# Sierpinski attention in a fused transformer: blocks of 16 keys in two score planes, products in 32x64 and 64x32 tiles

**Profile.** How to read it: one execution, slowest core, us unless ns; L and a number is a source line. 1 busy time by engine, 2 the same in 40 slices (tenths; PEclk the granted TensorE clock), 3 DMA queues, 4 the chain that set the end, 5 groups by cost and what they waited for, 6 DMA issues and landing times.

```text
span 3628.4 us, 161866 instructions
## 1 busy us (share of the span) xinstructions
PE 3057.8 (84%) x67516; PEld 2011.5 (55%) x67516; DVE 2606.6 (72%) x9159; ACT 1679.1 (46%) x1969; POOL 1335.2 (37%) x2047
## 2 busy tenths in 40 slices
PE   4798888889889888888888888888988988975699
PEld 1656655655555565565565665565565566553233
DVE  3877777786786787786787777778678778754544
ACT  3445454454454464554454545445445445435222
POOL 3424434533533532542542443353353354230000
PEclk8899999998999999999899999999889999987899
DMA  2101101110100100110110110110010010020000
GB/s 78 27 18 39 29 18 38 37 30 18 39 28 19 40 27 19 38 30 17 38 29 17 39 35 13 36 38 29 18 39 28 19 40 29 18 77 12 3 9 12
DMA packets 91118, 105.93 MB, mean 29 GB/s; under 512 B 64880, under 2 KB 68208, under 8 KB 90400
## 3 DMA queue, kind: packets, MB, share of 16 engines
q1 hardware_dynamic: 86944, 82.95, 8.2%
q10 hardware_dynamic: 3456, 12.58, 0.9%
HBM read 53.53 MB, written 29.36 MB: 23 GB/s over the span
## 4 chain that ended last, share of the span: by engine, by line
PE 63%; DVE 16%; issue 11%; ACT 9%; DMA 1%; SPq 0%; DVEq 0%; ACTq 0%
PE acc L648 23%; PE ring L606 15%; PE acc L557 5%; DVE red L1026 5%; PE ring L574 4%; ACT score L847 3%; PE acc L563 3%; DVE score L1075 2%; PE acc L738 2%; PE ring L727 2%; PE ring L728 2%; DVE q_t L1026 1%; PE red L668 1%; DVE res L928 1%; PE ring L622 1%
## 5 line engine op out<-in xcount | busy, mean ns | idle before, releaser
L648 PE MATMUL acc<-score,diag 32*32 32x128 f32 (+6 forms) x37440 | 939.4, 254 | 199.3 <-issue 167.9
L648 PEld LDWEIGHTS acc<-score,diag 32*32 32x32 f32 x37440 | 817.0, 137 | 348.3 <-issue 313.6
L606 PE MATMUL ring<-k_t,diag 32*32 32x64 f32 (+5 forms) x26688 | 900.1, 288 | 117.4 <-ACT score L847 63.6
L1026 DVE TENSOR_TENSOR red<-red,score 128x32 f32<-128x32 f32 (+5 forms) x2520 | 759.8, 301 | 265.1 <-ACT score L847 204.1
L1264 POOL TENSOR_TENSOR q_t<-q_t,score 128x64 f32<-128x64 f32 (+4 forms) x1728 | 860.5, 498 | 135.5 <-POOL q_t L1264 0.2
L606 PEld LDWEIGHTS ring<-k_t,diag 32*32 32x32 f32 x26688 | 630.1, 136 | 452.3 <-issue 391.5
L847 ACT ACTIVATE score<-ring 128x1024 f32<-128x1024 f32 (+3 forms) x456 | 419.7, 937 | 564.3 <-PE ring L606 564.3
L1075 DVE TENSOR_TENSOR score<-red,score 128x64 f32<-128x64 f32 (+6 forms) x3312 | 655.0, 273 | 0.8
L865 ACT ACTIVATE score<-score 128x1024 f32<-128x1024 f32 (+3 forms) x456 | 420.1, 967 | 93.2 <-DVE score L1075 92.6
L1239 POOL TENSOR_TENSOR n_t<-n_t 128x512 f32<-128x512 f32 x240 | 293.9, 1224 | 455.9 <-DMA v_scratch<-n_t 438.9
L1093 DVE TENSOR_TENSOR red<-red,score 128x64 f32<-128x64 f32 (+5 forms) x1536 | 387.3, 252 | 57.0 <-ACT score L865 1.8
(11 more groups left out here) (186 smaller groups left out, 2674.8 us busy)
## 6 DMA issues: line engine op xcount, KB each, us to landing
wb_s<-in_wb SPq DMA_DIRECT2D x24, 581.0 KB, 5.6
h_in<-h_scratch SPq DMA_DIRECT2D x24, 512.0 KB, 5.5
diag<-gl SPq DMA_DIRECT2D x768, 16.0 KB
v_scratch<-n_t SPq DMA_DIRECT2D x24, 512.0 KB, 4.4
diag<-v_scratch SPq DMA_DIRECT2D x768, 16.0 KB
h_scratch<-att ACTq DMA_DIRECT2D x24, 512.0 KB, 6.2
wa_s<-in_wa SPq DMA_DIRECT2D x24, 193.5 KB, 5.8
score<-in_x_t SPq DMA_DIRECT2D x8, 512.0 KB, 6.1
```

What stands on the lines that cost most here:

```text
L606: last = mm(view_block(dst[p, c:c + n], rs), diag[p, KEYS_AT[jh], p, jr], view_queries(k_t[p, :], rs), start=True, stop=True)
L648: last = mm(view_queries(acc[p, :], rs), diag[p, VALS_AT[jh], p, jr], view_block(score[p, col + off:col + off + n], rs), start=(j == 0), s ...
L1026: V.tensor_tensor(r, r, s, ALU.max).then_inc(s_max, 1)
```

**Old kernel.**

- median of 3 runs: 3631.6 us (3627.34 to 3641.57)
- the profiled execution: 3630.26 us, span 3628.4 us
- TensorE matmul busy: 3057.8 us (84%), 67,516 instructions
- VectorE busy: 2606.6 us (72%), 9,159 instructions
- ScalarE busy: 1679.1 us (46%), 1,969 instructions
- GpSimd busy: 1335.2 us (37%), 2,047 instructions
- granted TensorE clock, mean: 0.919 of full speed
- chain that ended last, by engine: PE 63%, DVE 16%, issue 11%, ACT 9%

**Reference program.**

```python
smask = ((i[:, None] & i[None, :]) == 0)          # 3^10 = 59049 of 1024^2 pairs
def layer(h, p):
    q, k, v = (split_heads(h @ w + b) for w, b in ((wq, bq), (wk, bk), (wv, bv)))
    scores = jnp.einsum('bhqd,bhkd->bhqk', q, k) * scale
    scores = scores * smask
    a = jax.nn.softmax(scores, axis=-1)
    att = merge_heads(jnp.einsum('bhqk,bhkd->bhqd', a, v)) @ wo + bo
    h = _ln(h + att, g1, be1)
    ff = jax.nn.gelu(h @ w1 + b1, approximate=False) @ w2 + b2
    return _ln(h + ff, g2, be2), None
...
h = _layernorm(x) * (1 + ca) + sa
x = x + ga * attention_stack(h)                    # the six layers
h = _layernorm(x) * (1 + cb) + sb
x = x + gb * moe(h)                                # 16 experts, top 4, and a shared one
```

**Modification.** Blocks have 16 tokens, of which there are 64, and the 16 heads are parted into two sides of 8 heads; a side is one plane of 128 partitions (8 heads x 16 keys). Each side has 16 x 3^6 = 11,664 columns, both together 23,328. A score product is a 32x64 tile (32 rows of heads' dimensions, 64 outputs) and a value product a 64x32 tile; both come four to a block. The blocks are ordered in three sets by the top bit of key block and query block: (0, 1), (0, 0), (1, 0), of 8 units each, so 24 units. The row maxima of the queries with top bit 1 are known after the first set. VectorE goes through the maxima and through its sums side by side in turn (192 and 64 instructions for an iteration, where there were 137 and 64), through the shift in 114 instructions (138); GpSimd sums the first two sets, VectorE the third. The division by the sums of an iteration moves into the score stage of the next one, the projections of the next iteration end earlier, and the second half of the feed-forward part goes into the gap between the stages.

```diff
-LO = 8
-BITS = 7
+LO = 16
+BITS = 6
...
+LOWS = BLOCKS // 2
+SETS = ((0, 1), (0, 0), (1, 0))
+SIDES = 2
+SIDE_HEADS = HEADS // SIDES
...
+def block_cols(low):
+    return LO << (BITS - 1 - bin(low).count("1"))
...
+def merged(dims):
+    out = []
+    for stride, n in dims:
+        if out and out[-1][0] == stride * n:
+            out[-1] = [stride, out[-1][1] * n]
+        else:
+            out.append([stride, n])
+    return out
+def query_dims(low):
+    return merged([[LO << k, 2] for k in range(BITS - 2, -1, -1) if not low >> k & 1] + [[1, LO]])
+def view(ap, first, dims):
+    return bass.AP(ap.tensor, ap.offset + first, [list(ap.ap[0])] + [list(d) for d in dims])
+def flat_like(ap, first, dims):
+    out, stride = [], 1
+    for _, n in reversed(dims):
+        out.insert(0, [stride, n])
+        stride *= n
+    return view(ap, first, out)
...
+PACKED = packing()
+SET_UNITS = len(PACKED)
+UNITS = [[(g, low, col) for low, col in mixed(unit)] for g in range(len(SETS)) for unit in PACKED]
+SUNITS = len(UNITS)
+UNIT_COLS = [sum(block_cols(low) for _, low, _ in unit) for unit in UNITS]
+UNIT = SIDES * HALF
+LAST = {q: [(g, low) for unit in UNITS for g, low, _ in unit if SETS[g][1] == q][-1] for q in (0, 1)}
...
+        big = sb("big", [128, 24 * SEQ])
+        kd = big[:, 0:4 * SEQ].rearrange("p (m j) -> p m j", j=BLOCKS)
+        vd = big[:, 4 * SEQ:8 * SEQ].rearrange("p (a m j) -> p a m j", a=SIDES, j=BLOCKS)
+        keys, vt, ct, qry = (big[:, (8 + i) * SEQ:(9 + i) * SEQ] for i in range(4))
+        den = big[:, 12 * SEQ:14 * SEQ].rearrange("p (q n) -> p q n", q=2)
...
+        def runs(units, apart):
+            out = []
+            for u in units:
+                for g, low, col in UNITS[u]:
+                    dims, n = query_dims(low), block_cols(low)
+                    if apart or len(dims) > 2:
+                        out += [(u, low, (a,), u * UNIT + a * HALF + col, n, a * HALF, dims) for a in range(SIDES)]
+                    else:
+                        out.append((u, low, (0, 1), u * UNIT + col, n, 0, [[HALF, SIDES]] + dims))
+            return out
+        def scores_of(run):
+            u, low, sides, first, n, _, dims = run
+            if len(sides) == 1:
+                return flat_like(score[:], first, dims)
+            inner = flat_like(score[:], first, dims[1:]).ap
+            return view(score[:], first, [[HALF, SIDES]] + [list(d) for d in inner[1:]])
+        def queries_of(ap, run):
+            return view(ap, run[5], run[6])
...
+        MAXP = runs(range(SUNITS), apart=True)
+        MAX_STEPS = len(MAXP)
+        SHIFTP = runs(range(SUNITS), apart=False)
+        POOLP = runs(range(2 * SET_UNITS), apart=False)
+        DVEP = runs(range(2 * SET_UNITS, SUNITS), apart=True)
...
+        DEN_AFTER, SPREAD_AFTER = 3, 5
+        REC_AFTER, NORM_ATT_AFTER = 3, 5
+        PE_SLOT = {7: ["project0"], 9: ["mean0"], 11: ["var0"], 15: ["up00"], 17: ["up01"], 20: ["down0"]}
+        DVE_SLOT = {7: ["add_att"], 9: ["centre0"], 11: ["norm0"], 21: ["add_ffn0"]}
+        ACT_SLOT = {9: ["square0"], 11: ["log0", "rstd0"], 13: ["affine0"], 16: ["gelu00"], 18: ["gelu01"]}
+        PE_LATE = ("up10", "up11", "down1")
+        ACT_LATE = ("gelu10", "gelu11")
...
+        E8_AFTER, E0_AFTER, ETOK_AFTER = 1, 3, 4
+        LOW_MAX_AFTER, ADD_FFN_AFTER, LOW_SHIFT_AFTER = 1, 3, 4
+        MEAN_AFTER, CENTRE_AFTER, SQUARE_AFTER, VAR_AFTER = 4, 8, 7, 7
+        RSTD_AFTER, NORM_AFTER, AFFINE_AFTER = 10, 13, 14
+        V_AFTER, K_AFTER, Q_AFTER = 12, 15, 18
+        VEV_AFTER, KEV_AFTER, QEV_AFTER = 15, 17, 20
...
+                for h in range(HEADS):
+                    p = slice(h * HD, (h + 1) * HD)
+                    sp.dma_start(kd[p, h % 4 * LO:(h % 4 + 1) * LO, :],
+                                 keys[p].rearrange("p (l j) -> p l j", l=LO)).then_inc(s_kx, 16)
...
                 pe.wait_ge(s_qev, it + 1)
-                pe.wait_ge(s_kx0, it * 256 + 256)
+                pe.wait_ge(s_kx, it * 256 + 256)
                 for u in range(SUNITS):
-                    if u == 1:
-                        pe.wait_ge(s_vev, ONE + it + 1)
-                    elif u >= 2:
+                    if u >= 2:
                         pe.wait_ge(s_free, ONE + it * SUNITS + u - 1)
-                    dst = ring[:, u % 2, :]
+                    elif u == 1 and with_tail:
+                        pe.wait_ge(s_dend, it * (len(DVEP) + 1))
                     pe.sem_inc(s_past, 1)
-                    for j, col, nj in ORDER[u]:
-                        if j == FIRST_HIGH:
-                            pe.wait_ge(s_kx1, it * 256 + 256)
-                            pe.sem_inc(s_past, 1)
-                        jh, jr = divmod(j, BLOCKS // 2)
+                    for g, low, col in UNITS[u]:
+                        j, q, dims = SETS[g][0] * LOWS + low, SETS[g][1], query_dims(low)
+                        for r in range(4):
+                            rows, to = slice(32 * r, 32 * r + 32), slice(r % 2 * 64, r % 2 * 64 + 64)
+                            last = mm(flat_like(ring[to, u % 2, :], r // 2 * HALF + col, dims), kd[rows, :, j],
+                                      view(qry[rows, :], q * HALF, dims), start=True, stop=True)
...
+                pe.wait_ge(s_free, ONE + it * SUNITS + SUNITS - 1)
+                pe.wait_ge(s_mev, it * 2 + 1)
+                rows_by_token(ring[:, 0, :], 1, s_rtr)
                 if with_tail:
-                    tail(it - 1, "down1")
+                    tail(it - 1, PE_LATE[0])
...
+                pe.wait_ge(s_m, it * M_STEPS + 2)
+                spread_rows(ring[:, 1, :], 1, s_mb)
+                pe.wait_ge(s_mev, it * 2 + 2)
+                rows_by_token(red, 0, s_rtr)
...
+                    for g, low, col in UNITS[u]:
+                        j, q, dims = SETS[g][0] * LOWS + low, SETS[g][1], query_dims(low)
+                        for t in range(4):
+                            rows, to = slice(t % 2 * 64, t % 2 * 64 + 64), slice(32 * t, 32 * t + 32)
+                            last = mm(view(acc[to, :], q * HALF, dims), vd[rows, t // 2, :, j],
+                                      flat_like(score[rows, :], u * UNIT + t // 2 * HALF + col, dims),
+                                      start=(j == 0), stop=((g, low) == LAST[q]), skip_group_check=True)
...
+                    if with_next and u == K_AFTER:
+                        pe.wait_ge(s_vev, ONE + it + 2)
+                        project(it + 1, "k", red)
+                    if with_next and u == Q_AFTER:
+                        pe.wait_ge(s_kev, it + 2)
+                        project(it + 1, "q", red)
...
+                    s, r = scores_of(run), queries_of(red[:], run)
+                    if low == 0 and g < 2:
+                        if g == 1 and not sides[0]:
+                            dve.wait_ge(s_mev, it * 2 + 1)
                         V.tensor_copy(r, s).then_inc(s_max, 1)
                     else:
-                        dve.wait_ge(s_max, base + newest[side])
+                        dve.wait_ge(s_max, base + newest[sides])
...
+                    if u == SET_UNITS - 1:
+                        mask_rows(1)
+                    if with_tail:
+                        if u == REC_AFTER:
+                            reciprocals(it - 1)
+                        if u == NORM_ATT_AFTER:
+                            norm_att(it - 1)
...
+                mask_rows(0)
+                row_maxima(1, ring[:, 0, :])
+                shift_operand(1)
...
+                for k, run in enumerate(SHIFTP):
+                    u = run[0]
+                    s = scores_of(run)
...
+                    if u == LOW_MAX_AFTER:
+                        row_maxima(0, red[:])
+                    if with_tail and u == ADD_FFN_AFTER:
+                        tail(it - 1, "add_ffn1")
+                    if u == LOW_SHIFT_AFTER:
+                        shift_operand(0)
...
+                for k, run in enumerate(DVEP):
+                    u, low, sides = run[:3]
+                    if k == 0 or DVEP[k - 1][0] != u:
                         dve.wait_ge(s_exp, it * SUNITS + u + 1)
-                    if k:
-                        dve.wait_ge(s_dend, base + k)
-                    s = view_block(score[:, col + off:col + off + n], rs)
-                    r = view_queries(red[:], rs)
-                    if k == 0:
+                    s, r = scores_of(run), queries_of(ring[:, 1, :], run)
+                    if low == 0:
                         V.tensor_copy(r, s).then_inc(s_dend, 1)
                     else:
+                        dve.wait_ge(s_dend, base + newest[sides])
                         V.tensor_tensor(r, r, s, ALU.add).then_inc(s_dend, 1)
...
+            def reciprocals(i):
+                dve.wait_ge(s_dtok, i + 1)
+                dve.wait_ge(s_etok, i + 1)
+                V.tensor_tensor(m_tok, acc[:, 0:TOK_HEADS], e_tok, ALU.add).then_inc(s_rec, 1)
```

(157 more changed lines are left out.)

407 lines of the change are left out of this document (149 added, 258 removed).

**Estimate beforehand.** VectorE, near 102 us of work, was to be the bound; with perhaps 12 us of waits an iteration takes 114 us, 18 less, 24 times: 3,632 - 430 = 3,200 us, range 3,050 to 3,470.

**Outcome.** The edit cost 7.6% of the run time.

The kernel takes 3914.5 us (3907.99 to 3916.81, four runs) against 3636.6 us in the same session: ratio 1.0763, 95% interval 1.0731 to 1.0795. It is 278 us slower, 11.6 us in each of the 24 iterations. The profiled execution has a span of 3915.0 us.

The account below looks back on a forecast made before the run.

Parts of the forecast that it names:

- The value product falls to about 26 us: TensorE's value product: from 39.1 to about 26 us an iteration for 11,664 column times, if four tiles run side by side.
- The forecast's 1,560 and 1,112 matmuls: TensorE's value and score products: about 1,560 and 1,112 matmuls before the change, 384 each afterwards.
- The strongest way to be slower: TensorE: tiles sharing a row or column group run apart, products 2 x 52 us, near 3,900 us; slower had chance 0.13.
- The score product falls to 26 us as well: TensorE's score product: from 37.5 to about 26 us an iteration, by the same rate for each column.
- The other work of TensorE grows by about 3 us: TensorE outside the two products: 37 us an iteration, growing by about 3, for a TensorE sum near 92 us.
- VectorE stays near 102 us and becomes the bound: VectorE's work in an iteration, 100.4 us before: near 102 us after the change, and then the bound.
- the maxima 37 us as worked out: VectorE's maxima: 192 x 0.065 + 24.4 = 37 us an iteration in place of about 41.
- An overlap of VectorE's sums with the next scores: Between iterations: VectorE's sums run beside the next scores, helping leave perhaps 12 us of waits around VectorE.
- a shorter gap between the stages: Between the stages: the gap gets shorter, with the overlap leaving perhaps 12 us of waits around VectorE.
- about 12 us of waits around VectorE: VectorE's waits in an iteration: perhaps 12 us, making 114 us an iteration, 18 less than before.
- GpSimd's sums grow by a third: GpSimd's sums: they grow by a third and stay behind the other engines.

**Why the prediction was wrong.**

The main cause of the loss against the kernel before is the place of the sums of the softmax weights. GpSimd makes two thirds of them, and the products that collect them by token stand behind the fourth score unit of the next iteration. GpSimd's sums end 5.8 to 6.2 us after TensorE gets there; TensorE stands, its granted clock goes to 0.50, and 24 products take 10.3 us. VectorE is idle for 12.9 us of this time. With the products put four units later and all work kept, the kernel took 3699.8 us in place of 3914.5; with half of GpSimd's additions left out 3702.9 us; with both 3650.3 us. So 215 of the 278 us hang on that stop. Over the 24 iterations the later order took 126 us off the wait and 53 off the products; these two make 179 of the 215. The half clock is not the work of the wait alone: where GpSimd had fewer additions and TensorE didn't wait, the products still took 6.7 to 8.7 us in the loop.

This is not the whole miss. With the stop mostly gone the kernel takes 3,650 to 3,700 us, still 450 to 500 above the 3,200 forecast. That larger part was read from the traces and not shown by a run.

An iteration as TensorE goes through it, in us, from the two traces (before: 1508 to 1640; after: 1635.3 to 1779.4):

| | before | after |
|---|---|---|
| value stage, with the next projections | 53 | 42.3 |
| turn of the loop, until the first scores | 2 | 4.3 |
| wait for GpSimd | 0 | 6.2 |
| products by token | 2 | 10.3 |
| scores, norm, feed-forward | 59 | 6.4 + 51.6 |
| from the last score unit to the first value product | 16 | 22.8 |
| sum | 132 | 144 |

- *The value product falls to about 26 us because four tiles of a block run side by side.* Right: 627.4 / 24 = 26.1 us, 2.24 ns for each of 11,664 columns, the rate of the four 32x32 tiles before (39.1 us for 17,496). The Trainium skill, "TensorEngine Tiling (Array Packing)", Key Properties, says that different tiles can load weights and multiply in parallel; the value product agrees, at 26.1 us. The forecast's 1,560 and 1,112 matmuls an iteration are records, two to a product; like with like, it is 780 and 556 products against 384. The sum went by columns and doesn't hang on this.
- *The strongest way to be slower was that tiles sharing a row or column group don't run at once, near 3,900 us.* The time was met, the mechanism was not: two at a time would have asked 52 us of the value product. A right time doesn't show its cause.
- *The score product falls to 26 us as well.* It took 33.5. By the trace's clock record, on the mean of 24 iterations, 12.9 of these 33.5 us ran at a granted clock of 0.50 (before, 5.9 of 37.5); at the full clock it would be near 27 us, an estimate that counts the time at 0.50 half. The first four units, after a stop of 3.9 us, ran at 0.57 and took 6.6 us.
- *The other work of TensorE grows by about 3 us, to a sum of 92.* The products by token alone went from 2 to 10.3 us: 24 in place of 8, at 0.43 us each in place of 0.24. TensorE was busy for 110.7 us of the iteration.
- *VectorE stays near 102 us and becomes the bound.* Its work was 108 us, and the maxima 37 us as worked out (895.3 / 24). But it was not the bound: with 62 of its additions left out (11.5 us an iteration) the time fell by 10 us in all, not by 275. Those were its sums of weights; its maxima were not put to this trial.
- *An overlap of VectorE's sums with the next scores, and a shorter gap between the stages, leave about 12 us of waits around VectorE.* This is the term that failed: they were 36 us (31 before), 24 more than forecast in each of 24 iterations, or 576 us of the 714 us between 3,200 and 3,914.5; the 6 us of extra work are 144 more. The sums had ended at 1611.3, before the first score at 1612.5, so they overlapped none; and the gap between the stages did not shrink but grew from 16 to 22.8 us on TensorE. Of the 36 us the products by token make 12.9, score units not yet delivered some 13 (its idle times behind ScalarE's copies, added up from 1632 to 1776), norm and feed-forward about 7, and the transposed maxima 2. The first was shown by runs: with the products four units later 26 us of waits were left. The others were only read from the trace: TensorE holds the up and down products, and waits for gelu, between score units.
- *GpSimd's sums grow by a third and stay behind the other engines.* This is the step that made the stop, 12.9 of the 36 us. The forecast gave no start, no length and no moment at which the result is asked for. Counted from the first value product of the iteration, the sums ran from 0.6 to 44.0 us in the kernel before, and TensorE asked for them at 52.6. In the kernel after they ran from 6.8 to 59.1 us, and TensorE asked at 53.5: the value stage became 10 us shorter, but the turn of the loop and four score units were put ahead of the products. So 8.6 us of slack became 5.6 us of lateness, because the sums lasted 9.0 us longer (52.3 in place of 43.4, a fifth more and not a third) and began 6.2 us later. They began later because GpSimd's multiplication stands ahead of them in its program and waits for ScalarE's copy (1569.8), while the first weights were ready at 1561.5. No run has moved this start.

What stays open: 63 us over before are left with the products later, 14 with the additions left out too. Without the wait and the products, the score stage hardly got shorter (59 to 58 us), though its product took 4 us less, and the gap behind it got 7 us longer; the trace points to the feed-forward pieces between the units and in the gap, and no run has tested that.

**What to carry to other kernels.**

Give every side engine a time of start and of end, and set them beside the moment at which its result is asked for: work that ran hidden comes out when it starts later or lasts longer, and here it did both (6.2 us and 9.0 us, against a slack of 8.6). Put the consumer of a late result as far behind the last point at which other work is ready as the order allows; four score units of distance were worth 215 us here. A wait named at a stop may hide another that ends almost with it, as with the key transfers, whose halving started TensorE 0.6 us earlier on the mean and not 4. One iteration is a small sample: the shown wait under the later order was 0.58 us, the sum over the launch 48.3.

**What the runs showed of the hardware.**

- The same fp32 product, weights of 128x128 against 8 columns, took 0.43 us at a granted clock of 0.50 (1.2 GHz) and 0.22 us where the clock was full. In the run with fewer GpSimd additions the pace changed in the middle of the 24.
- At the 21 turns of the loop TensorE stands for 3.4 to 4.8 us in the kernel after, and for 3.1 to 3.7 us where half of the key transfers are left out and the last is issued 6 us earlier. In that run it stands for nothing (0.0 us) where the loop is entered (158.9) and where it is left (3119.9). The kernel before shows the same: 0.0 us at these two places, and 1.8 to 2.4 us at each of the 21 turns between them.
- GpSimd's cost of a column hangs on the width of the instruction. Its additions of weights (fp32) took on the mean 250 ns at 32 columns, 321 at 64, 462 at 128, 732 at 256 and 1,285 at 512: about 0.18 us for each instruction and 2.16 ns for each column, an estimate from these five. So the 7,776 - 1,024 = 6,752 columns that a set has behind its first block, in 37 instructions, took 24.3 us with the short pauses between them, 3.6 ns a column.
